# Layer 3's expert weights copied from memory to memory into one table of 128 rows and one of 48 rows per expert, and loaded from there

## The chip, the cores and the metric

The kernel runs on one core of a Trainium2 chip. TensorE (PE) multiplies matrices, VectorE (DVE), ScalarE (ACT) and GpSimd (POOL) do elementwise work, and SyncE (SP) issues transfers. ACT and POOL issue transfers too. Sixteen DMA engines, which all of these share, move the bytes. The metric is the device time of one execution in microseconds (us).

## The reference

Four layers work on 1,024 tokens of 256 channels (x is 4 x 256 x 256). Each layer does `x = x + ffn(cond(x))`. `cond` is a forward and a backward decay scan over each sequence, whose quotient is multiplied by `sigmoid(x)`. The feed-forward parts are mixtures of experts:

- layer 0: 8 experts, top 2, one 256 x 256 matrix each
- layer 1: 8 experts with capacity, gate, up and down matrices
- layer 2: 8 experts and a shared one, GELU
- layer 3: 60 experts, top 4, gate and up matrices of 176 x 256 and a down matrix of 256 x 176 per expert, beside a shared expert of width 704:

```
gu_e = x @ w13_e.T
h = jax.nn.silu(gu_e[:, :I]) * gu_e[:, I:]
return (acc + cw_e[:, None] * (h @ w2_e.T), None)
```

All data are float32. The expert weights of layer 3 are 60 x 528 KB, some 32 MB.

## The kernel before

Each engine has a program of its own, written out by hand, and semaphores tie them together. What stands first in an engine's code is issued first, so an instruction that can't proceed holds back all that stand behind it on its engine. In the names of transfers in a trace, `in_w` is any of the weight inputs with its number left out.

**Layers 0 to 2** hold the tokens as columns in SBUF. SP loads small weight chunks into `wring` (L319, L334), two or three ahead. DVE, POOL and ACT split or weigh operands and PE adds into `ps_acc`. Beside each layer's products DVE and POOL compute the scans of the next layer. Each layer begins on ACT with `input_sigmoid` (L711), which waits for `x_upd`, the sum from the layer before. In layer 2 the function `activate` (L763) takes a chunk's gate product from PSUM, and for the chunk after it splits weights (L730); PE waits for both.

**The zero fill.** Early in layer 0 ACT issues four transfers of 3,036 KB (L702) that fill `xs`, the memory in which the tokens of layer 3 are later gathered by expert.

**Layer 3** routes 4,096 token choices into at most 91 tiles of 128 rows, each of one expert. POOL scatters tokens to `xs` (L980), SP reads the list of tile experts, and then 91 tile steps follow. For tile `j`, SP loads the expert's gate and up weights (L352, 128 rows of 2,816 bytes) and its down weights (L353, 88 rows of 2,048 bytes, the two halves of 88 channels side by side) into one of `RING` = 8 slots of `arena`. A slot is refilled when PE has finished the tile that used it (`o_ps`). Tokens of two tiles come with one transfer (L361, 2 x 128 rows of 1,056 bytes), issued behind the weights in SP's program. PE transposes the tokens (L619), multiplies (L632), transposes the hidden rows in two parts of 88 channels (L640) and multiplies them by the down weights (L650). ACT and DVE split, activate and copy. POOL scatters the result by row to `y_out` (L986). At the end SP loads `y_out` back and DVE sums four rows per token.

Of the kernel before, what the change touches and what calls it, by code (L numbers as in the profile page):

```python
# [7 lines left out]
P = 128  # L8
F32 = mybir.dt.float32
# [9 lines left out]
B, T, C = 4, 256, 256  # L19
N = B * T  # L20
KC = C // P
# [6 lines left out]
I1 = 176  # L28
# [3 lines left out]
E3, K3 = 60, 4  # L32
ISH = 704
CH3 = -(-ISH // P)
IH = I1 // 2
MAXTILES = E3 + (K3 * N - E3) // P
XW = C + 8
NOTOK = K3 * N
# [4 lines left out]
XTILES = MAXTILES + MAXTILES % 2  # L43
# [6 lines left out]
def build(nc, t):  # L50
    xs = nc.dram_tensor("xs", (XTILES * P, XW), F32, kind="Internal").ap()
    y_out = nc.dram_tensor("y_out", (K3 * N, C), F32, kind="Internal").ap()
    with ExitStack() as ctx:
        def sb(name, shape, dt=F32):
            return ctx.enter_context(nc.sbuf_tensor(name, shape, dt))

        def sem(name):
            return ctx.enter_context(nc.semaphore(name))
# [4 lines left out]
        arena = sb("arena", [P, (6 + LAYERS) * LN])  # L63
# [7 lines left out]
        ident = sb("ident", [P, P])  # L71
# [76 lines left out]
        xg_lo = sb("xg_lo", [P, 2, C], F32R)  # L148
        sg3 = sb("sg3", [P, 2, I1])
        h3 = sb("h3", [P, 2, I1])  # L150
        hT3 = sb("hT3", [IH, 2, 2 * P])
        zrow = sb("zrow", [P, XW])


        y_ext = arena[:, 0:2 * TT * XW].rearrange("p (b k c) -> p b k c", b=2, c=XW)
        shw_at, ring_w = 6 * LN, KC * 2 * I1 + 2 * C
        shw = arena[:, shw_at:shw_at + CH3 * 3 * C].rearrange("p (j n) -> p j n", n=3 * C)
        ring_at = ([2 * TT * XW + n * ring_w for n in range(RING - 2)]
                   + [shw_at + CH3 * 3 * C + n * ring_w for n in range(2)])
        w13 = [arena[:, at:at + KC * 2 * I1] for at in ring_at]  # L160
        w2 = [arena[0:IH, at + KC * 2 * I1:at + ring_w] for at in ring_at]
        xg = arena[:, 0:XRING * XW].rearrange("p (r c) -> p r c", c=XW)
        o3 = scanbuf[:, 0:ORING * C].rearrange("p (r c) -> p r c", c=C)
        yk = arena[:, 0:TT * K3 * C].rearrange("p (k c n) -> p k c n", c=K3, n=C)
# [70 lines left out]
        idx_ready, xs_sent = sem("idx_ready"), [sem("xs_sent0"), sem("xs_sent1")]  # L235
        shw_in, sh_gu, sh_act, sh_h = sem("shw_in"), sem("sh_gu"), sem("sh_act"), sem("sh_h")
        sh_down, sh_x, sh_base = sem("sh_down"), sem("sh_x"), sem("sh_base")
        w_tile = [sem(f"w_tile{r}") for r in range(RING)]
        x_pair = [sem(f"x_pair{r}") for r in range(XRING // 2)]
        o_sent = [sem(f"o_sent{r}") for r in range(ORING)]  # L240
# [42 lines left out]
        def quarter(tile, c, h):  # L283
            return tile[:, c, h * HALF:(h + 1) * HALF]
# [8 lines left out]
        def _(sp):  # L293
# [13 lines left out]
            for part in range(3):  # L307
                r = part * GCOLS
                sp.dma_start(bias[r:r + E, 0, :], t["be"]).then_inc(bias_in, 16)
                sp.dma_start(bias[r:r + E + 1, 1, :], t["b2"]).then_inc(bias_in, 16)  # L310

            def load_chunks(f, src, width, chunks=None, used=None):

                used, per_chunk = (f.w_lo, 2) if used is None else used

                def body(j, slot):
                    if not (isinstance(j, int) and j < 2):
                        sp.wait_ge(used, per_chunk * (j - 1))
                    sp.dma_start(wring[:, slot, 0:width],  # L319
                                 src[bass.ds(j * P, P), :]).then_inc(f.w_in[slot], 16)  # L320
                if chunks is None:
                    over_pairs(sp, f.n, body)
                else:
                    for j in chunks:
                        body(j, j % 2)
# [20 lines left out]
            def load_weights(j):  # L346

                r = j % RING
                e = sp.value_load(te_row[0:1, j:j + 1], min_val=0, max_val=E3 - 1)
                if j >= RING:  # L350
                    sp.wait_ge(o_ps, j - (RING - 1))
                sp.dma_start(w13[r], t["w13"][bass.ds(e * P, P), :]).then_inc(w_tile[r], 16)  # L352
                sp.dma_start(w2[r], t["w2"][bass.ds(e * IH, IH), :]).then_inc(w_tile[r], 16)  # L353

            def load_x(j):

                r = j % XRING
                for n in (j - XRING, j + 1 - XRING):
                    if n >= 0:
                        sp.wait_ge(o_sent[n % ORING], 16 * (n // ORING) + 16)  # L360
                sp.dma_start(xg[:, r:r + 2, :], xs[j * P:(j + 2) * P, :].rearrange("(r p) c -> p r c", p=P)  # L361
                             ).then_inc(x_pair[r // 2], 16)

            for j in range(RING):
                load_weights(j)
            for b in range(2):
# [22 lines left out]
        def _(pe):  # L389
# [215 lines left out]

            xt_bank = [ps_acc[:, 0, 0:C], ps_acc[:, 0, HALF:HALF + C]]
            gu_bank = [ps_acc[:, 1, 0:2 * I1], ps_acc[:, 1, HALF:HALF + 2 * I1]]
            ht_bank = [ps_g[0:IH, 0:2 * P], ps_u[0:IH, 0:2 * P]]
            o_bank = [ps_w[:, 0:C], ps_m[:, 0:C]]

            def known(j, least):
# [23 lines left out]
            def turn_h(j, r):  # L635
                pe.wait_ge(h_sb, j + 1)
                if not known(j, 2):
                    pe.wait_ge(ht_sb, j - 1)
                for c in range(2):
                    last = nc.tensor.transpose(ht_bank[r % 2][:, c * P:(c + 1) * P],  # L640
                                               h3[:, r % 2, c * IH:(c + 1) * IH], ident[:, :])
                last.then_inc(ht_ps, 1)

            def down3(j, r, lap):
                pe.wait_ge(w_tile[r], 32 * lap + 32)
                pe.wait_ge(ht_sb, j + 1)
                if not known(j, 2):
                    pe.wait_ge(o_sb, j - 1)
                for c in range(2):
                    last = mm(o_bank[r % 2], hT3[:, r % 2, c * P:(c + 1) * P],  # L650
                              w2[r][:, c * C:(c + 1) * C], start=(c == 0), stop=(c == 1))
                last.then_inc(o_ps, 1)

            def tile_step(j, r, lap):
# [24 lines left out]
        def _(act):  # L679
# [14 lines left out]
            def exp_euk(l):  # L694
                act.wait_ge(ukmin, l + 1)
                fn(euk[:, l], euk[:, l], ACT.Exp).then_inc(euk_ready, 1)

            exp_euk(0)
            act.wait_ge(zrow_ready, 2)
            group = XTILES // 4  # L700
            for n in range(4):
                act.dma_start(xs[n * group * P:(n + 1) * group * P, :].rearrange("(j p) c -> p j c", p=P),  # L702
                              zrow[:, :].unsqueeze(1).broadcast_to([P, group, XW])).then_inc(xs_zero, 16)

            def input_sigmoid(l):
                if l == 0:
                    act.wait_ge(in_x, 16)
                for n, (c, h) in enumerate(QUARTERS):
                    if l:
                        act.wait_ge(x_upd, 4 * (l - 1) + n + 1)  # L710
                    fn(quarter(yT, c, h), quarter(xT, c, h), ACT.Sigmoid).then_inc(y_sig, 1)  # L711

            def softmax_exp(n, tile):
                act.wait_ge(exp_in, n)
# [2 lines left out]
            def copy_gT(l):  # L717
                for h in range(2):
                    act.wait_ge(gT_ps, 2 * l + h + 1)
                    nc.scalar.copy(gT[:, h * HALF:(h + 1) * HALF],  # L720
                                   ps_gates[h][:, 0:HALF]).then_inc(gT_ready, 1)
# [28 lines left out]
            def activate(l, f, func, bias_of, skip_u, width):  # L750
                def body(j, slot):
                    if bias_of:
                        nc.scalar.copy(b1_col[:, slot:slot + 1], b1[:, bass.ds(j, 1)]).then_inc(b1_ready, 1)
                    for h in range(2):
                        q = 2 * j + h
                        act.wait_ge(f.g_done, q + 1)
                        if not (isinstance(q, int) and q < 2):
                            act.wait_ge(f.p_ready if skip_u else f.u_read, q - 1)
                        kw = {}
                        if bias_of:  # L760
                            act.wait_ge(b1_ready, j + 1)
                            kw = {"bias": b1_col[:, slot:slot + 1]}
                        fn(act_h[:, h, :], ps_g[:, :], func, **kw).then_inc(f.g_read, 1)  # L763
                        if isinstance(q, int) and q == 0:
                            copy_gT(l)
                        if not (isinstance(j, int) and not 2 <= j + 1 < f.n):
                            if f is not f2 or h == 0:
                                split_w(f, j + 1, 1 - slot, width, h == 1)
                        if f is f2:
                            continue  # L770
                        act.wait_ge(f.p_ready, q + 1)
                        if not (isinstance(q, int) and q < 2):
                            act.wait_ge(f.h_used, q - 1)
                        nc.scalar.copy(hid[:, h, 0, :], prod_h[:, h, :]).then_inc(f.h_hi, 1)  # L774
                if f is f2:
                    for j in range(f.n):
                        body(j, j % 2)
                else:
                    over_pairs(act, f.n, body, last_peeled=True)
# [3 lines left out]
            copy_gT(0)  # L783
            for l in range(1, LAYERS):
                exp_euk(l)
            input_sigmoid(1)
            split_in(1, f1, 3 * C)
            softmax_exp(2, ex[:, :, 0:E + 2])
# [204 lines left out]
        def _(dve):  # L993
# [343 lines left out]
            softmax_out(E3, K3, 0, 4)  # L1337

            gu_bank = [ps_acc[:, 1, 0:2 * I1], ps_acc[:, 1, HALF:HALF + 2 * I1]]
            ht_bank = [ps_g[0:IH, 0:2 * P], ps_u[0:IH, 0:2 * P]]  # L1340

            xt_bank = [ps_acc[:, 0, 0:C], ps_acc[:, 0, HALF:HALF + C]]

# [123 lines left out]
```

## Time and profile before

| | |
|---|---|
| median of 3 runs | 718.1 us (712.44 to 721.27) |
| profiled execution | 718.5 us, span 716.7 us |
| PE busy | 583.7 us, 81% of the span |
| DVE busy | 540.6 us, 75% |
| POOL busy | 362.5 us, 51% |
| ACT busy | 267.0 us, 37% |
| DMA | 103.78 MB, mean 145 GB/s |

The shares are averages over stages with different limits. Layer 0 lasts to about 146 us, layer 1 to 273 us, layer 2 to 364 us, then comes layer 3's routing with the shared expert, from 440 to 688 us the tile steps, and at the end the sum. A DMA share is the mean busy share of the 16 engines in a stretch; packets that overlap can bring it over 1. `q1` is SP's DMA queue, `q10` ACT's, `q0` POOL's. An engine name with a q (SPq, ACTq) is its sequencer, and for a transfer such a row tells how long the issue took, not the transfer.

### The profile page before, as it was taken

The numbers are of one execution on the slowest core, as the hardware profiler recorded it, in microseconds if no ns is written. First come the engines' busy times: TensorE is split into PE (matmuls) and PEld (weight loads), VectorE is DVE, ScalarE is ACT, GpSimd is POOL, SyncE is SP. The second block draws the span as 40 slices with busy tenths as digits, with TensorE's granted clock in tenths as the row PEclk, the third lists the DMA queues.
The fourth block names the chain that finished last, engine by engine and source line by source line (L and its number), as shares of the span: only waits on it lengthen the run. The fifth ranks groups of instructions, "written<-read, shape, count | busy, mean of one in ns | idle before, by whom it ended". The sixth has DMA issues, their size and how long they took to land. (4 is left out here: it accounts for less than half of the span.)

```text
span 716.7 us, 9813 instructions
## 1 busy us (share of the span) xinstructions
PE 583.7 (81%) x2549; PEld 423.5 (59%) x2564; DVE 540.6 (75%) x984; ACT 267.0 (37%) x558; POOL 362.5 (51%) x339
## 2 busy tenths in 40 slices
PE   0675689959988997899989997988889889889980
PEld 0455233437766665455564466877778778777770
DVE  5999899987999986499968214767666777676738
ACT  5020400053322325222233124656555656666620
POOL 3530375442766633298801771656555566565530
PEclk9996699989999997799979998999999999999995
DMA  8990011111101110001030852998888889998625
GB/s 289 342 313 1 0 30 29 30 51 38 45 27 39 44 44 1 15 30 44 16 132 8 266 179 77 288 273 262 269 258 250 265 274 280 273 279 250 187 99 196
DMA packets 62313, 103.78 MB, mean 145 GB/s; under 512 B 9126, under 2 KB 34539, under 8 KB 62137
## 3 DMA queue, kind: packets, MB, share of 16 engines
q1 hardware_dynamic: 44521, 82.24, 37.4%
q10 hardware_dynamic: 11840, 12.44, 5.5%
q0 software_dynamic: 5904, 8.56, 3.6%
q8 instruction: 19, 0.31, 0.2%
q14 instruction: 29, 0.24, 0.1%
HBM read 81.18 MB, written 29.74 MB: 155 GB/s over the span
## 5 line engine op out<-in xcount | busy, mean ns | idle before, releaser
L986 POOL DMA_INDIRECT y_out<-scanbuf,arena x91 | 145.8, 1602 | 111.2 <-ACT scanbuf L848 79.0
L1347 DVE TENSOR_TENSOR w_lo<-arena,w_hi 128x704 fp32r<-128x704 f32 x91 | 81.2, 893 | 39.1 <-ACT w_hi L830 39.0
L1061 DVE TENSOR_TENSOR_SCAN scanbuf<-decay,arena 128x256 f32<-128x256 f32 (+1 forms) x128 | 109.1, 907 | 0.0
L830 ACT CAST w_hi<-arena 128x704 fp32r<-128x704 f32 x91 | 71.2, 782 | 0.0
L632 PE MATMUL ps_acc<-w_hi,xg_hi 128*128 128x352 f32 x182 | 67.7, 372 | 0.6 <-DVE xg_lo L1350 0.6
L619 PE MATMUL ps_acc<-ident,arena 128*128 128x128 f32 x182 | 37.8, 291 | 32.3 <-DMA arena<-xs 31.7
L632 PE MATMUL ps_acc<-w_lo,xg_hi 128*128 128x352 f32 x182 | 59.7, 328 | 0.0
L632 PE MATMUL ps_acc<-w_hi,xg_lo 128*128 128x352 f32 x182 | 59.6, 327 | 0.0
L464 PE MATMUL ps_acc<-work,wring 128*128 128x512 f32 x128 | 57.6, 594 | 0.5 <-issue 0.5
L1076 DVE RECIPROCAL scanbuf<-scanbuf 128x256 f32<-128x256 f32 x32 | 55.8, 1745 | 0.6
L650 PE MATMUL ps_w<-arena,hT 88*128 88x256 f32 x184 | 47.3, 379 | 0.6 <-issue 0.6
L650 PE MATMUL ps_m<-arena,hT 88*128 88x256 f32 x180 | 46.8, 382 | 0.6 <-issue 0.6
L619 PEld LDWEIGHTS ps_acc<-ident,arena 128*128 128x128 f32 x182 | 21.2, 143 | 43.0 <-DMA arena<-xs 38.7
L980 POOL DMA_INDIRECT xs<-arena,slot_i x32 | 31.9, 997 | 28.3 <-DVE slot_i L1328 17.5
L502 PE MATMUL ps_g<-y_hi,w_hi 128*128 128x512 f32 x84 | 41.8, 498 | 3.3 <-POOL y_lo L921 2.7
L1350 DVE TENSOR_TENSOR xg_lo<-ps_acc,xg_hi 128x256 fp32r<-128x256 f32 x91 | 38.2, 419 | 7.1 <-ACT xg_hi L832 6.7
L832 ACT CAST xg_hi<-ps_acc 128x256 fp32r<-128x256 f32 x91 | 34.0, 373 | 19.2 <-PE ps_acc L619 18.8
L1362 DVE TENSOR_TENSOR h<-sg,ps_acc 128x176 f32<-128x176 f32 x91 | 30.2, 332 | 14.0 <-ACT sg L843 13.5
L909 POOL TENSOR_TENSOR w_lo<-wring,w_hi 128x512 fp32r<-128x512 f32 (+1 forms) x22 | 22.5, 1028 | 35.7 <-ACT w_hi L736 35.7
L843 ACT ACTIVATE sg<-ps_acc 128x176 f32<-128x176 f32 x91 | 28.9, 317 | 29.2 <-PE ps_acc L632 25.5
L890 POOL TENSOR_TENSOR scanbuf<-scanbuf 128x256 f32<-128x256 f32 x24 | 25.2, 1052 | 28.5 <-DVE scanbuf L1061 28.5
L774 ACT CAST hid<-work 128x512 fp32r<-128x512 f32 x22 | 13.7, 622 | 68.8 <-DVE work L1223 68.8
(208 smaller groups left out, 1367.4 us busy)
## 6 DMA issues: line engine op xcount, KB each, us to landing
arena<-in_w SPq DMA_DIRECT2D x91, 352.0 KB
arena<-in_w SPq DMA_DIRECT2D x91, 176.0 KB
xs<-zrow ACTq DMA_DIRECT2D x4, 3036.0 KB, 21.9
arena<-xs SPq DMA_DIRECT2D x46, 264.0 KB, 4.9
wring<-in_w_l SPq DMA_DIRECT2D x11, 384.0 KB, 3.1
arena<-y_out SPq DMA_DIRECT2D x8, 512.0 KB, 6.9
wring<-in_w_l SPq DMA_DIRECT2D x10, 256.0 KB, 2.7
arena<-in_w_sh SPq DMA_DIRECT2D x1, 2304.0 KB, 9.2
```

The costliest lines, as they stand in the source:

```text
L464: last = mm(quarter(ps_acc, c, h), wring[:, slot, k * C + c * P:k * C + (c + 1) * P], hid0[:, h, k, :], start=False, stop=(k == KC - 1 and ...
L502: last = mm(ps[:, :], w, x, start=(k == 0 and n == 0), stop=(k == KC - 1 and n == 2))
L619: last = nc.tensor.transpose(xt_bank[r % 2][:, c * P:(c + 1) * P], xg[:, j % XRING, c * P:(c + 1) * P], ident[:, :])
L632: last = mm(gu_bank[r % 2], x, w, start=(c == 0 and n == 0), stop=(c == KC - 1 and n == 2))
L650: last = mm(o_bank[r % 2], hT3[:, r % 2, c * P:(c + 1) * P], w2[r][:, c * C:(c + 1) * C], start=(c == 0), stop=(c == 1))
L830: nc.scalar.copy(w13_hi[:, r % 2, :], w13[r]).then_inc(wt_hi, 1)
L832: nc.scalar.copy(xg_hi[:, r % 2, :], xt_bank[r % 2]).then_inc(xt_sb, 1)
L986: nc.gpsimd.indirect_dma_start(y_out, bass.IndirectOffsetOnAxis(ap=xg[:, j % XRING, C:C + 1].bitcast(I32), axis=0), o3[:, j % ORING, :], N ...
L1061: v.tensor_tensor_scan(out, dec, seg(src, s), 0.0, ALU.mult, ALU.add).then_inc(scan_step, 1)
L1076: v.reciprocal(rden[:, par, :], rden[:, par, :]).then_inc(m_step, 1)
L1347: v.tensor_tensor(w13_lo[:, r % 2, :], w13[r], w13_hi[:, r % 2, :].bitcast(F32), ALU.subtract).then_inc(wt_lo, 1)
L1350: v.tensor_tensor(xg_lo[:, r % 2, :], xt_bank[r % 2], xg_hi[:, r % 2, :].bitcast(F32), ALU.subtract).then_inc(xt_lo, 1)
```

## The change

- Two tables are added in memory. `w3` has 128 rows of 3,840 bytes per expert: gate and up weights, and beside them the first 128 of the 176 down rows. `w3b` has the other 48 down rows of 1,024 bytes.
- A function `relay(g)` on ACT copies four experts from the inputs to the tables with four memory-to-memory transfers. There are 15 groups. Seven are issued in layer 0, behind the last `exp_euk`; eight in layer 2, one per chunk, behind the first activation of the chunk.
- SP waits for all 60 relay transfers (`w3_out`) before the first `load_weights`. It then loads 128 rows of 3,840 bytes and 48 rows of 1,024 bytes per tile, where it loaded 128 and 88 rows.
- The zero fill moves from ACT to SP, ahead of layer 0's weight loads.
- The hidden rows are cut at 128 and 48 channels instead of 88 and 88. The tables that DVE copies (`hT3`) have 128 partitions, not 88.

```diff
+    w3 = nc.dram_tensor("w3", (E3 * P, KC * 2 * I1 + C), F32, kind="Internal").ap()
+    w3b = nc.dram_tensor("w3b", (E3 * IB, C), F32, kind="Internal").ap()
...
+            sp.wait_ge(zrow_ready, 2)
+            group = XTILES // 4
+            for n in range(4):
+                sp.dma_start(xs[n * group * P:(n + 1) * group * P, :].rearrange("(j p) c -> p j c", p=P),
+                             zrow[:, :].unsqueeze(1).broadcast_to([P, group, XW])).then_inc(xs_zero, 16)
+
             def load_chunks(f, src, width, chunks=None, used=None):
...
-                sp.dma_start(w13[r], t["w13"][bass.ds(e * P, P), :]).then_inc(w_tile[r], 16)
-                sp.dma_start(w2[r], t["w2"][bass.ds(e * IH, IH), :]).then_inc(w_tile[r], 16)
+                sp.dma_start(w3_tile[r], w3[bass.ds(e * P, P), :]).then_inc(w_tile[r], 16)
+                sp.dma_start(w2[r][1], w3b[bass.ds(e * IB, IB), :]).then_inc(w_tile[r], 16)
...
+            sp.wait_ge(w3_out, 16 * 4 * (E3 // W3GROUP))
             for j in range(RING):
                 load_weights(j)
...
                 for c in range(2):
-                    last = nc.tensor.transpose(ht_bank[r % 2][:, c * P:(c + 1) * P],
-                                               h3[:, r % 2, c * IH:(c + 1) * IH], ident[:, :])
+                    rows = P if c == 0 else IB
+                    last = nc.tensor.transpose(ht_bank[r % 2][0:rows, c * P:(c + 1) * P],
+                                               h3[:, r % 2, c * P:c * P + rows], ident[:, :])
...
-            act.wait_ge(zrow_ready, 2)
-            group = XTILES // 4
-            for n in range(4):
-                act.dma_start(xs[n * group * P:(n + 1) * group * P, :].rearrange("(j p) c -> p j c", p=P),
-                              zrow[:, :].unsqueeze(1).broadcast_to([P, group, XW])).then_inc(xs_zero, 16)
...
+            w13_e = t["w13"].rearrange("(e p) n -> e p n", p=P)
+            w2_e = t["w2"].rearrange("(e i) n -> e i n", i=IH)
+            w3_e = w3.rearrange("(e p) n -> e p n", p=P)
+            w3b_e = w3b.rearrange("(e i) n -> e i n", i=IB)
+            down_at = KC * 2 * I1
+
+            def relay(g):
+
+                es = slice(g * W3GROUP, (g + 1) * W3GROUP)
+                act.dma_start(w3_e[es, :, 0:down_at], w13_e[es, :, :]).then_inc(w3_out, 16)
+                act.dma_start(w3_e[es, 0:IH, down_at:], w2_e[es, :, 0:C]).then_inc(w3_out, 16)
+                act.dma_start(w3_e[es, IH:P, down_at:], w2_e[es, 0:P - IH, C:]).then_inc(w3_out, 16)
+                act.dma_start(w3b_e[es, :, :], w2_e[es, P - IH:IH, C:]).then_inc(w3_out, 16)
...
+                        if f is f2 and h == 0 and EARLY3 + j < E3 // W3GROUP:
+                            relay(EARLY3 + j)
...
+            for g in range(EARLY3):
+                relay(g)
             input_sigmoid(1)
```

`W3GROUP` is 4, `EARLY3` is 7, `IB` is 48.

Three places show how the instructions stand now. The first is ACT in layer 0, between the exponentials of `exp_euk` and layer 1's sigmoid. Before:

```order
15 L720 COPY gT<-ps_m 128x512
16 L696 ACTIVATE arena<-arena 128x2048 x3
17 L711 ACT_TABLE_LOAD
18 L711 ACTIVATE yT<-xT 128x512 x4
19 L736 CAST w_hi<-wring 128x512
```

The same place now (the four transfers of one relay, of which seven such groups stand in a row):

```order
14 L745 COPY gT<-ps_m 128x512
15 L713 ACTIVATE arena<-arena 128x2048 x3
16 L733 DMA w<-in_w 512x704
17 L734 DMA w<-in_w 4x88x256
18 L735 DMA w<-in_w 4x40x256
19 L736 DMA w3b<-in_w 192x1x256
```

Twenty-eight transfers now stand ahead of layer 1's sigmoid on ACT. The shape printed is that of the destination.

The second place is ACT in layer 2, the third and fourth activation with the weight split between them. Before:

```order
84 L763 ACTIVATE work<-ps_g,b_col 128x512
85 L753 COPY b_col<-b 128x1
86 L763 ACTIVATE work<-ps_g,b_col 128x512
87 L730 CAST w_hi<-wring 128x256
88 L763 ACTIVATE work<-ps_g,b_col 128x512
```

Now:

```order
112 L778 COPY b_col<-b 128x1
113 L788 ACTIVATE work<-ps_g,b_col 128x512
114 L733 DMA w<-in_w 512x704
115 L734 DMA w<-in_w 4x88x256
116 L735 DMA w<-in_w 4x40x256
117 L736 DMA w3b<-in_w 192x1x256
118 L755 CAST w_hi<-wring 128x256
119 L788 ACTIVATE work<-ps_g,b_col 128x512
```

The weight split and the next activation stand behind a relay in eight chunks of the ten.

The third place is SP at its first loads of layer 0's weights, where the zero fill now stands ahead:

```order
22 L318 DMA bias<-in_b 9x256
23 L323 DMA xs<-zrow 128x23x264 [waits zrow_ready]
24 L323 DMA xs<-zrow 128x23x264 x3
25 L333 DMA wring<-in_we 128x512 x2
```

Before, the two `wring` transfers followed the bias directly, and the four of `xs` stood on ACT.

## Rows read from the trace of the kernel before

**Rows 1.** `windows`: stretch, duration, busy us (instructions) by engine, clock, DMA share, GB/s.
```profile
16.00:50.00 34.00, 22.93 (x76) 17.80 (x77) 33.49 (x42) 5.36 (x7) 15.03 (x16) 0.90 1.09 342
52.00:54.00 2.00, 0.34 (x2) 0.32 (x3) 2.00 (x5) 0.00 (x0) 0.00 (x0) 1.00 0.17 53
83.00:146.00 63.00, 58.37 (x141) 24.22 (x141) 59.57 (x66) 3.54 (x3) 38.14 (x48) 1.00 0.09 25
285.00:360.00 75.00, 70.22 (x229) 39.96 (x235) 62.19 (x85) 17.96 (x40) 52.30 (x59) 0.94 0.09 25
550.00:600.00 50.00, 43.47 (x259) 38.02 (x258) 34.97 (x73) 30.94 (x74) 29.58 (x19) 1.00 0.89 269
```

**Rows 2.** The chain of waits, 513 to 530 us: start us, us, what.
```profile
513.35 5.38 DMA arena<-xs
518.78 0.44 PE ps_acc L619 x2
519.22 0.97 PE ps_acc L632 x6
520.18 0.88 PE ps_m L650 x4
...
522.28 1.50 POOL y_out L986
...
524.54 5.35 DMA y_out<-scanbuf,arena
```

**Rows 3.** Timeline of PE, first and last tile's first product: start us, us, engine, line.
```profile
440.34 0.63 PE L632 MATMUL ps_acc<-w_hi,xg_hi 128*128 128x352 f32 x1 [0.59 <-DVE xg_lo L1350]
...
681.01 0.41 PE L632 MATMUL ps_acc<-w_hi,xg_hi 128*128 128x352 f32 x1
...
683.27 0.40 PE L632 MATMUL ps_acc<-w_hi,xg_hi 128*128 128x352 f32 x1
```

**Rows 4.** DMA queues of the whole span: packets, MB, share of 16 engines.
```profile
q1 hardware_dynamic: 44521, 82.24, 37.4%
q10 hardware_dynamic: 11840, 12.44, 5.5%
```

**Rows 5.** DMA queue of POOL from 550 to 600 us: packets, MB, share.
```profile
q0 software_dynamic: 887, 1.06, 6.6%
```

**Rows 6.** Timeline of ACT's sequencer, the zero fill.
```profile
14.70 0.40 ACTq L702 DMA_DIRECT2D xs<-zrow  x1
...
29.75 9.01 ACTq L702 DMA_DIRECT2D xs<-zrow  x1
38.78 1.28 ACT L711 ACT_TABLE_LOAD   x1 [22.18 <-issue]
```

**Rows 7.** Timeline of ACT, end of layer 0.
```profile
83.35 1.91 ACT L696 ACTIVATE arena<-arena 128x2048 f32<-128x2048 f32 x1
85.28 1.28 ACT L711 ACT_TABLE_LOAD   x1
146.25 1.23 ACT L711 ACTIVATE yT<-xT 128x512 f32<-128x512 f32 x2 [59.69 <-DVE xT L1099]
```

**Rows 8.** Timeline of ACT in layer 2.
```profile
291.43 0.59 ACT L720 COPY gT<-ps_m 128x512 bf16<-128x512 bf16 x1
...
334.48 0.69 ACT L763 ACTIVATE work<-ps_g,b_col 128x512 f32<-128x512 f32 x1 [2.57 <-PE ps_g L502]
...
341.54 0.69 ACT L763 ACTIVATE work<-ps_g,b_col 128x512 f32<-128x512 f32 x1 [2.58 <-PE ps_g L502]
```

**Rows 9.** Timeline of SP's sequencer.
```profile
11.82 0.83 SPq L319 DMA_DIRECT2D wring<-in_we  x2
...
397.23 0.36 SPq L352 DMA_DIRECT2D arena<-in_w  x1
```

**Rows 10.** One line of the program, PE's first use of `wring`: duration ns min/median/max, first and last start us.
```profile
L464 PE MATMUL ps_acc<-work,wring x128: 592/592/668, 83.9 to 148.0; 128*128 128x512 f32 x128
```

**Rows 11.** One line, DVE's copy of the hidden rows.
```profile
L1368 DVE COPY hT<-ps_g x46: 413/420/421, 445.2 to 687.5; 88x256 f32<-88x256 f32 x46
```

More of the change, by code:

```diff
@@ L35 @@
 IH = I1 // 2
+IB = I1 - P
+W3GROUP = 4
+EARLY3 = 7
 MAXTILES = E3 + (K3 * N - E3) // P
@@ L150, in build @@
         h3 = sb("h3", [P, 2, I1])
-        hT3 = sb("hT3", [IH, 2, 2 * P])
+        hT3 = sb("hT3", [P, 2, 2 * P])
         zrow = sb("zrow", [P, XW])
@@ L156, in build @@
         shw_at, ring_w = 6 * LN, KC * 2 * I1 + 2 * C
+        w3_w = KC * 2 * I1 + C
         shw = arena[:, shw_at:shw_at + CH3 * 3 * C].rearrange("p (j n) -> p j n", n=3 * C)
@@ L160, in build @@
         w13 = [arena[:, at:at + KC * 2 * I1] for at in ring_at]
-        w2 = [arena[0:IH, at + KC * 2 * I1:at + ring_w] for at in ring_at]
+        w3_tile = [arena[:, at:at + w3_w] for at in ring_at]
+        w2 = [(arena[:, at + KC * 2 * I1:at + w3_w], arena[0:IB, at + w3_w:at + ring_w]) for at in ring_at]
         xg = arena[:, 0:XRING * XW].rearrange("p (r c) -> p r c", c=XW)
@@ L237, in build @@
         sh_down, sh_x, sh_base = sem("sh_down"), sem("sh_x"), sem("sh_base")
+        w3_out = sem("w3_out")
         w_tile = [sem(f"w_tile{r}") for r in range(RING)]
@@ L607, in _ @@
             gu_bank = [ps_acc[:, 1, 0:2 * I1], ps_acc[:, 1, HALF:HALF + 2 * I1]]
-            ht_bank = [ps_g[0:IH, 0:2 * P], ps_u[0:IH, 0:2 * P]]
+            ht_bank = [ps_g[:, 0:2 * P], ps_u[:, 0:2 * P]]
             o_bank = [ps_w[:, 0:C], ps_m[:, 0:C]]
@@ L649, in down3 @@
                 for c in range(2):
-                    last = mm(o_bank[r % 2], hT3[:, r % 2, c * P:(c + 1) * P],
-                              w2[r][:, c * C:(c + 1) * C], start=(c == 0), stop=(c == 1))
+                    rows = P if c == 0 else IB
+                    last = mm(o_bank[r % 2], hT3[0:rows, r % 2, c * P:(c + 1) * P],
+                              w2[r][c], start=(c == 0), stop=(c == 1))
                 last.then_inc(o_ps, 1)
@@ L1339, in _ @@
             gu_bank = [ps_acc[:, 1, 0:2 * I1], ps_acc[:, 1, HALF:HALF + 2 * I1]]
-            ht_bank = [ps_g[0:IH, 0:2 * P], ps_u[0:IH, 0:2 * P]]
+            ht_bank = [ps_g[:, 0:2 * P], ps_u[:, 0:2 * P]]
             xt_bank = [ps_acc[:, 0, 0:C], ps_acc[:, 0, HALF:HALF + C]]
```

## The prediction, made before the changed kernel ran

> **What bounds the kernel now.** I read the stretches first, then the chain of waits, then single timelines. In layers 0 and 2 the 16 DMA engines are nearly idle: share 0.09, 25 GB/s, while DVE and PE are busy nine tenths [rows 1]. In the tile steps the share is 0.89 at 269 GB/s [rows 1], and the chain of waits there alternates between a token transfer of 5.4 us, one tile of PE and a result scatter of 5.4 us [rows 2]. Two tiles run without a wait 2.26 us apart (681.01 to 683.27), but 90 steps take 242.9 us (440.34 to 683.27), 2.70 us each [rows 3]. So some 0.44 us per tile, 40 us in all, is waiting for DMA.
>
> **Which DMA engines do that work.** SP's queue held 44,521 packets [rows 4]. Counted in the code, SP's transfers have 40,316 rows of data: 128 for each of 46 plain loads (5,888), 51 of the bias, 768, 128 and 1 for the shared weights and the tile list, 91 x 128 and 91 x 88 expert rows, 46 x 256 token rows, and 8 x 128 and 4 x 256 at the end. That leaves 4,205 closing packets. ACT's queue shows what these are: 4 x 2,944 data rows and 64 more make its 11,840 [rows 4], 16 per transfer. 197 of SP's transfers have an outermost count of 128, so 3,152; the bias loads of 8 and 9 rows and the tile list take 51 and 1, if a transfer of 8 rows closes 8 times. What is left, 1,001, is 91 x 11. So the 88-row loads ran on 11 engines, not 16: the outermost count is dealt out in equal parts to the largest number of engines, up to 16, that divides it. Eleven engines therefore carry, per tile, 8 rows of 2,816 bytes, 8 of 2,048, 8 of 1,056, and 3.6 KB of scatter (1.06 MB in 50 us [rows 5], over 18.5 tiles and 16 engines): 50.9 KB in 2.70 us, 18.9 GB/s. The other five carry 34.5 KB. The share expected from that, (11 + 5 x 0.68) / 16 = 0.90, is the measured 0.89. The Trainium skill, DMA: Bandwidth & Descriptors, in its section on why a DMA increments its semaphore by 16, gives that rule, with the slowest dimension of both sides counting; by that rule, the trace agrees.
>
> **What the new loads save.** 128 and 48 rows both divide by 16. Each engine then carries 8 x 3,840 + 3 x 1,024 + 8,448 + 3,600 = 45.8 KB per tile. At 18.9 GB/s that is 2.42 us. The zero fill ran at 342 GB/s, 21.4 per engine [rows 1], which gives 2.14, under PE's 2.26. I take the middle of 2.26 and 2.42, 2.34: 90 x 0.36 = **32 us saved**, bounds 25 and 40. If this cover goes, PE's own pitch is next.
>
> **What the relays cost ACT.** An issuer is held when too much is outstanding. The zero fill puts 184 rows and a closing packet on each engine, four times, 740 packets. ACT's first issue took 0.40 us, the last 9.01, and ended at 38.76 [rows 6]. The fill ended at about 52.3 us (53 GB/s over 2 us is 0.3 us of work [rows 1]); 13.5 us at 342 GB/s are 273 packets per engine still outstanding when the last was accepted. So ACT goes on once no more than about 273 packets per engine are left.
>
> A relay of four experts has as outermost counts 512 for the gate and up weights, and 4 on one side or both for the three down transfers (4 x 88, 4 x 40, 4 x 48). By the divisor rule read above the first goes to 16 engines, 32 rows and a closer each. The other three go to 4 engines, 88, 40 and 48 rows of 1,024 bytes and 3 closers each. So four engines get 212 packets and 270 KB per relay, the other twelve 33 packets and 90 KB. 273 packets are 1.29 relays.
>
> How long do four engines take for 270 KB? No transfer of before goes from memory to memory. At the tile steps' 18.9 GB/s, the row with reads and writes mixed, it is 14.3 us; at the fill's 21.4, 12.6 us; if one engine read (14.3) and wrote (12.6) in turn, 26.9 us. I take **T = 14.3** as the nearest row and keep 12.6 and 26.9. The skill's same page, under Latency and other measured facts, has copies between memory tensors at up to 214 GB/s over 16 engines; that would be T = 20 and, by the formula below, some 832 us. No row here shows it.
>
> *Seven relays in layer 0.* They start at 83.35, when the last exponential does, and ACT next has work at 146.25 [rows 7]. ACT is free when 7 - 1.29 = 5.71 relays have drained, plus five weight chunks of SP on the same engines at 0.9 us (8 x 2,048 bytes): 83.35 + 81.7 + 4.5 = 169.5, **23 us late**. The 59.7 us that ACT idled cover the rest. Nothing covers the lateness: x's sigmoid gates layer 1's input, its router and all behind.
>
> *Eight relays in layer 2.* The first stands behind the copies that end at 292.0. Chunks are 7.06 us apart (334.48 to 341.54), and ACT passes the eighth relay's place at 342.2 [rows 8]. Eight relays in 50 us are wanted and a relay takes 14.3, so the queue never runs empty, and ACT leaves the eighth when 6.71 have drained: 292.0 + 96.0 + 5.4 (six chunks) = 393.4, **51 us late**. Queued behind each relay on ACT are the next chunk's weight split and the next activation, for which PE waits, then DVE behind PE.
>
> In one formula the lateness is 12.42 T - 103.2.
>
> **Edits at nothing.** SP's new wait: the relays are all drained 18 us (1.29 T) after the eighth was accepted, by about 435 us on the new clock, and SP reaches its first expert load at 397.2 [rows 9] plus 74 us. Were it late, every microsecond would count. The zero fill on SP: the fill takes some 37 us from 12 us on, and the two first chunks of layer 0 now land behind it at about 50 us instead of 15, SP being held until then; PE uses them first at 83.9 [rows 9, 10]. ACT's 24 us that become free there were spent ahead of an idle stretch. DVE's copy of hidden rows goes by columns, 256 per row, 420 ns [rows 11], and so do PE's products; cutting 88 and 88 into 128 and 48 leaves the columns.
>
> **Sum.** 718.5 + 23 + 51 - 32 = **761 us**. The profiled execution's 718.5 is 0.4 over the median of the runs, which I let stand.
>
> **The rivals.**
> - *The relays spread over all 16 engines*, if source and destination are taken as flat rows (4 x 88 = 352 divides by 16). For it: the first relay transfer was merged to 512 rows. Against: the others' steps between experts differ from those between rows on one side, which stays a count of 4. Then a relay is 80 packets and 135 KB per engine, 7.1 us: ACT is free at 83 + 3.6 x 7.1 = 109 in layer 0, and at 292 + 4.6 x 7.1 = 325 in layer 2, both in time. The change is then faster, 718.5 - 32 = 686 us. It decides at the divisor of the down transfers. Chance 0.12.
> - *Four engines, but quick.* With twelve idle, four may run above the 21.4 GB/s each that sixteen reached together. At T = 12.0 (22.5 GB/s) the sum is 733, at 10.9 no change, at 10 707. Chance 0.15.
> - *Four engines, and reading and writing cost each other time.* T over 18: above 807 us; midway, at T = 20.6, 839; at 26.9, 917. Nothing in the profile has both halves in memory. Chance 0.20, half of it above 839.
> - *My forecast*, T from 12 to 18 around 14.3: 733 to 807. Chance 0.53.
>
> **Numbers.** 761 is the likeliest. The range goes from 705, into the quick case, to 839; it leaves out the spread case and the upper half of the slow one, some two in ten. Two per cent, about what a measurement of this kernel can tell, is 14 us. Faster (below 704): the spread case and a little of the quick one, 0.15. Within: most of the quick case, 0.14. Slower: 0.71.
>
> **What would show it.** On ACT's sequencer: relay issues of several microseconds each, the sigmoid of layer 1 at about 170 us, and idle time of ACT "issue" ahead of it. In layer 2: chunks some 14 us apart instead of 7. In the tile steps: pitch 2.34 us, DMA share well over 0.89 if the engines still bind, and SP's queue with 16 closing packets per 48-row load. If ACT's relays are issued in under a microsecond, the divisor or the 273 packets are wrong. If the pitch stays at 2.7 us, it was not the eleven engines that bound the tiles, and the result would be 32 us worse.

## The result: 8% slower, most of it on ScalarE in layers 0 and 2, and nothing back in the tile steps

The changed kernel takes 777.0 us (median, 768.6 to 778.7) against 719.3 for the kernel before, a ratio of 1.081 with an interval of 1.075 to 1.088. The forecast was 761, with a range of 705 to 839.

Read stage by stage, the 58.7 us between the spans (716.7 and 775.4) lie as follows. The starts are those of ACT's first sigmoid of a layer, and of the activation `sg` of the first and the last tile.

| | before | after | lost in the stage |
|---|---|---|---|
| layer 1's sigmoid | 146.25 | 161.16 | 14.9 |
| layer 2's sigmoid, ahead of the relays | 273.93 | 291.42 | 2.6 |
| layer 3's sigmoid | 364.07 | 419.59 | 38.0 |
| first tile | 442.5 | 498.3 | 0.3 |
| last tile | 684.5 | 739.1 | -1.2 |
| end | 716.7 | 775.4 | 4.1 |

So the relays cost 53 us in the two stages that hold them. In the tile steps, where 32 us were to come back, 1.2 did. The 4.1 us at the end lie behind the last tile, where the same products ran at a lower granted clock. The first row below is the changed kernel, the second the kernel before at the same place (stretch, duration, PE, PEld, DVE, ACT, POOL busy, clock, DMA share, GB/s):

```profile
743.00:750.00 7.00, 6.77 (x17) 4.71 (x18) 0.13 (x1) 0.37 (x1) 1.97 (x2) 0.52 0.01 0
688.00:694.00 6.00, 6.00 (x30) 5.26 (x31) 0.48 (x1) 0.74 (x2) 1.97 (x2) 1.00 0.09 6
```

The kernels of e4 and e10 below have such a stretch there too and those of e1 and e9 don't, so what brings it is open.

The issues on ACT's sequencer, from the timeline of the changed kernel (start us, how long the issue took), are those of the last relay in layer 0:

```profile
146.32 1.91 ACTq L733 DMA_DIRECT2D w<-in_w  x1
148.26 1.73 ACTq L734 DMA_DIRECT2D w<-in_w  x1
150.01 7.47 ACTq L735 DMA_DIRECT2D w<-in_w  x1
157.51 2.31 ACTq L736 DMA_DIRECT2D w3b<-in_w  x1
159.86 1.28 ACT L722 ACT_TABLE_LOAD   x1 [74.19 <-issue]
161.16 1.15 ACT L722 ACTIVATE yT<-xT 128x512 f32<-128x512 f32 x2
```

In [rows 7] the sigmoid followed 59.7 us of waiting for DVE; now ACT comes late, and the idle time ahead of it is called "issue". The seven relays begin at 79.63 and the last three start at 122.89, 134.78 and 146.32: a relay takes 12 us. In layer 2 the same shows in each chunk (timeline of ACT and its sequencer):

```profile
380.63 0.69 ACT L788 ACTIVATE work<-ps_g,b_col 128x512 f32<-128x512 f32 x1 [3.17 <-PE ps_g L517]
380.64 0.58 ACTq L733 DMA_DIRECT2D w<-in_w  x1
381.25 0.65 ACTq L734 DMA_DIRECT2D w<-in_w  x1
381.93 3.44 ACTq L735 DMA_DIRECT2D w<-in_w  x1
385.40 2.43 ACTq L736 DMA_DIRECT2D w3b<-in_w  x1
387.92 0.40 ACT L755 CAST w_hi<-wring 128x256 fp32r<-128x256 f32 x1 [6.60 <-issue]
388.23 0.68 ACT L788 ACTIVATE work<-ps_g,b_col 128x512 f32<-128x512 f32 x1
```

The weight split of the next chunk waits for four issues, and PE for the split. From 356.59 to 380.63, two chunks, are 24.0 us: 12 us each instead of 7.06 [rows 8].

The DMA queues of the page (packets, MB, share) confirm how the relays were dealt out:

```profile
q1 hardware_dynamic: 53176, 94.68, 38.2%
q10 hardware_dynamic: 18660, 32.44, 12.1%
```

Fifteen relays have 15 x 1,216 = 18,240 data rows. The other 420 packets are 15 x 28: 16 closing packets for the merged transfer and 4 for each of the three down transfers. The down transfers ran on 4 engines. SP's queue comes out in the same way at 16 closing packets for each load of 48 rows, as the prediction had it: 48,452 data rows (with the zero fill in them) and 4,724 closing packets.

In the tile steps (498 to 740 us) three quarters of the chain of waits are now PE's. The pitch of two tiles that wait for nothing has grown. PE's weight loads of the changed kernel (start us, us, line, tile, rows*columns) show where:

```profile
651.08 0.35 PEld L667 LDWEIGHTS ps_m<-arena,hT 128*128 128x128 f32 x2
651.75 0.29 PEld L667 LDWEIGHTS ps_m<-arena,hT 48*128 48x128 f32 x2 [0.33 <-issue]
652.38 0.17 PEld L656 LDWEIGHTS ps_g<-ident,h 128*128 128x128 f32 x2 [0.33 <-DVE h L1391]
652.55 0.25 PEld L634 LDWEIGHTS ps_acc<-ident,arena 128*128 128x128 f32 x2
652.77 0.19 PEld L647 LDWEIGHTS ps_acc<-w_hi,xg_hi 128*128 128x128 f32 x1
...
655.38 0.19 PEld L647 LDWEIGHTS ps_acc<-w_hi,xg_hi 128*128 128x128 f32 x1
```

Ahead of the first load of 48 rows and ahead of the first load of 128 rows behind it, the weight loader stands idle for 0.33 us. The other loads of this tile follow one another without a gap, while the products in front of them still run. One tile takes 2.61 us (652.77 to 655.38) where [rows 3] has 2.26, so of the 0.66 us of the two gaps the tile grows by 0.35. The product itself shows it too: by form, 48 rows have a mean of 429 ns and 128 rows 379.

### The profile page after: what moved, and what is told of

Read it like the earlier page. It is cut to its first block and busy times, and to the rows that moved or that the text cites. A ratio compares the mean times of both kernels' runs of the same rounds, so it can differ in the third digit from the quotient of the medians.

```text
span 775.4 us, 9874 instructions
## 1 busy us (share of the span) xinstructions
PE 625.9 (81%) x2549; PEld 419.1 (54%) x2564; DVE 537.0 (69%) x984; ACT 264.5 (34%) x558; POOL 356.0 (46%) x339
## 5 line engine op out<-in xcount | busy, mean ns | idle before, releaser
L1090 DVE TENSOR_TENSOR_SCAN scanbuf<-decay,arena 128x256 f32<-128x256 f32 (+1 forms) x128 | 103.2, 861 | 0.0
L1252 DVE TENSOR_TENSOR work<-work,ps_w 128x512 f32<-128x512 f32 x42 | 28.8, 685 | 54.8 <-ACT work L788 51.2
L479 PE MATMUL ps_acc<-work,wring 128*128 128x512 f32 x128 | 57.6, 595 | 0.6 <-issue 0.6
L667 PE MATMUL ps_w<-arena,hT 128*128 128x256 f32 (+1 forms) x184 | 57.2, 410 | 0.6 <-issue 0.6
L667 PE MATMUL ps_m<-arena,hT 128*128 128x256 f32 (+1 forms) x180 | 55.0, 404 | 0.6 <-issue 0.6
L938 POOL TENSOR_TENSOR w_lo<-wring,w_hi 128x512 fp32r<-128x512 f32 (+1 forms) x22 | 22.5, 1028 | 49.2 <-ACT w_hi L761 49.2
L933 POOL TENSOR_TENSOR w_lo<-wring,w_hi 128x256 fp32r<-128x256 f32 x10 | 7.9, 786 | 77.8 <-ACT w_hi L755 77.8
L517 PEld LDWEIGHTS ps_g<-y_hi,w_hi 128*128 128x128 f32 x84 | 17.3, 206 | 45.1 <-ACT w_hi L755 36.5
L495 PE MATMUL ps_acc<-work,wring 128*128 128x512 f32 x80 | 38.5, 607 | 0.5 <-issue 0.2
L667 PEld LDWEIGHTS ps_w<-arena,hT 128*128 128x128 f32 (+1 forms) x184 | 30.0, 189 | 16.4 <-issue 16.4
```

Source lines behind the costliest of these rows:

```text
L479: last = mm(quarter(ps_acc, c, h), wring[:, slot, k * C + c * P:k * C + (c + 1) * P], hid0[:, h, k, :], start=False, stop=(k == KC - 1 and ...
L495: last = mm(quarter(ps_acc, c, h), wring2[:, j % 3, off + c * P:off + (c + 1) * P], prod_h[:, h, :], start=False, stop=last_one)
L517: last = mm(ps[:, :], w, x, start=(k == 0 and n == 0), stop=(k == KC - 1 and n == 2))
L667: last = mm(o_bank[r % 2], hT3[0:rows, r % 2, c * P:(c + 1) * P], w2[r][c], start=(c == 0), stop=(c == 1))
L1090: v.tensor_tensor_scan(out, dec, seg(src, s), 0.0, ALU.mult, ALU.add).then_inc(scan_step, 1)
```

## The experiments

Each run is timed beside the kernel before, whose median was 717 to 720 us. "Pitch" is (last start - first start) / 90 of `sg` in the tile steps: 2.69 us in the kernel before, 2.68 in the changed one. Against the kernel before, at a limit of 2%, e6 and e9 are faster, e5 and e11 are unclear, and e1 to e4, e7, e10 and e12 are the same; e8 ran once. So differences of a few microseconds are read together with the pitch and the waits. e1 to e4 were timed on one chip, e5 to e8 on a second and e9 to e12 on a third; between chips the ratios are what compares.

### Where the tiles' 32 us went: the tables as inputs

Three kernels take the tables as inputs, laid out before the launch, and have no relays. They differ in where the hidden rows are cut (`CUT` is 128, 112 or 96; the table of 128 rows has zeros below the cut).

```diff
-    w3 = nc.dram_tensor("w3", (E3 * P, KC * 2 * I1 + C), F32, kind="Internal").ap()
-    w3b = nc.dram_tensor("w3b", (E3 * IB, C), F32, kind="Internal").ap()
+    w3, w3b = t["w3"], t["w3b"]
...
-            sp.wait_ge(w3_out, 16 * 4 * (E3 // W3GROUP))
...
-            for g in range(EARLY3):
-                relay(g)
...
+CUT = 128
+IB = I1 - CUT
...
-                    rows = P if c == 0 else IB
+                    rows = CUT if c == 0 else IB
```

> The two tables are inputs, laid out before the kernel starts; there are no relays and no wait for them. Loads of 128 and 48 rows, products over 128 and 48 rows and the zero fill on SP are as in the changed kernel. Theory P (PE pays at each step from 128 rows to 48 and back): the unblocked pitch stays at 2.61 us, the mean near 2.68 us against 2.70 before, so the total is about 717 us, a saving of 2 us instead of 32. Rival R (the relays leave something behind that slows the tile steps, the memory layout or the traffic): without them the pitch is 2.34 us and the total 686 us.

Measured: 720.7 us, ratio 1.0025 (0.999 to 1.006), pitch 2.69 us. Theory P holds, and the relays leave nothing behind in the tile steps.

> As e1_table_input_128, but the hidden rows are cut at 112 and 64. Theory P in its form 'the second product uses 64 rows or fewer, which is another arrangement of the array': pitch 2.61 us unblocked and 717 us in total, as with 48. Rival P' (only a count like 48, that is no power of two, costs it): the pitch falls to 2.4 to 2.5 us and the total to 693 to 702 us. The Trainium skill, TensorEngine Tiling (Array Packing), Key Properties, has it that a change of tiling mode drains the engine, and that 64 rows are a mode of their own; by that rule it is 717.

Measured: 722.9 us, ratio 1.005 (1.001 to 1.008), pitch 2.73 us, with the same 0.33 us gaps ahead of the loads of 64 rows and of the transposes:

```profile
604.24 0.29 PEld L666 LDWEIGHTS ps_m<-arena,hT 64*128 64x128 f32 x2 [0.33 <-issue]
604.86 0.16 PEld L655 LDWEIGHTS ps_g<-ident,h 128*112 128x112 f32 x2 [0.33 <-DVE h L1372]
```

The tile around them takes 2.60 us (602.64 to 605.24, first load of L646). So 64 rows cost what 48 do. The Trainium skill (TensorEngine Tiling (Array Packing), Key Properties) has the rule that a change of tiling mode drains the engine. These gaps agree with it if products over 64 rows or fewer count as another mode; the traces show the idle weight loader, not the reason for it.

> As e1_table_input_128, but the hidden rows are cut at 96 and 80, both over 64 and both divisible by 16; each DMA engine carries 47.9 KB per tile (8 x 3840, 5 x 1024, 8448, 3600). Theory P: PE's floor is 2.26 us again, and DMA sets the pitch, 47.9 KB at 18.9 GB/s = 2.53 us, so 718.5 - 90 x 0.17 = 703 us, down to 691 us at 20 GB/s. Rival P'' (any two unequal row counts cost PE 0.35 us): 2.61 us unblocked, 717 us. If neither the engines nor PE bound the tiles, 718 us.

Measured: 713.7 us, ratio 0.995 (0.992 to 0.999), pitch 2.60 us. The gaps are gone, as the weight loads show:

```profile
549.53 0.78 PEld L666 LDWEIGHTS ps_m<-arena,hT 96*128 96x128 f32 x4
550.34 0.34 PEld L655 LDWEIGHTS ps_g<-ident,h 128*96 128x96 f32 x2
550.67 0.25 PEld L633 LDWEIGHTS ps_acc<-ident,arena 128*128 128x128 f32 x2
550.89 0.19 PEld L646 LDWEIGHTS ps_acc<-w_hi,xg_hi 128*128 128x128 f32 x1
```

From 548.61 (the same line's load one tile earlier) to 550.89 are 2.28 us. 96 and 80 cost nothing, though they are unequal. Against e1, timed beside it, this run is 7 us shorter: so much does the cut at 128 and 48 cost where the tokens still come late. But the total missed 703 by 11 us: PE got its time back and then waited for tokens (its weight loader 21.4 us between 500 and 650 us, where the kernel of e1 had 7.2). Something other than the engines' bytes held the tiles.

### Whether the tiles wait for bytes or for the request

In the kernel before, the tokens of tiles j - 2 and j - 1 are asked for behind the weights of tile j, and those wait for tile j - 7. The next run asks four tiles earlier; the ring of 16 token slots has the room.

```diff
-            for j in range(0, RING - 2, 2):
+            for j in range(0, RING + 2, 2):
                 load_x(j)
...
-                if j % 2 == 0:
-                    load_x(j - 2)
+                if j % 2 == 0 and j + 2 < MAXTILES:
+                    load_x(j + 2)
```

> The kernel before, with each token transfer issued four tiles earlier: five pairs ahead of the loop, then tiles j + 2 and j + 3 behind the weights of tile j where it was j - 2 and j - 1. Loads, rows and bytes are unchanged, 88 rows on eleven engines included. Theory B (the eleven engines' throughput, 50.9 KB per tile at 18.9 GB/s, set the 2.69 us): the tiles then wait for weights instead of tokens, pitch 2.69 us, total 718 us. Theory L (the tokens are asked for only when tile j - 7 is done, and the 5 us until they land are longer than the 2 steps of PE left until they are used; the engines had room): the pitch falls towards PE's 2.26 us or what 50.9 KB take at 21.4 GB/s, 2.38 us, total 690 us, waits for arena<-xs gone.

Measured: 708.8 us, ratio 0.989 (0.979 to 0.999), pitch 2.57 us. It lies between the two. The waits for tokens are gone and waits for weights stand in their place, as the chain of waits of this run shows (start us, us, what):

```profile
562.12 11.72 DMA arena<-in_w
573.86 0.79 ACT w_hi L830
...
578.77 10.64 DMA arena<-in_w
```

Both theories were half right. The token request was the wait that ended last, and 0.12 us per tile behind it stood the weight loads. On eleven engines, 50.9 KB in 2.57 us are 19.8 GB/s each, at a mean DMA share of 0.95. That it was the uneven split that held them isn't shown by this run, and e11 below speaks against it.

> e3_table_input_96 with the tokens issued four tiles earlier. Theory B: e3 had 2.60 us where 47.9 KB at 18.9 GB/s are 2.53; nothing changes, 711 to 714 us. Theory L: e3 waited for tokens; 47.9 KB at 21.4 GB/s are 2.24 us and PE's floor is 2.26, so pitch 2.3 us, total 714 - 90 x 0.3 = 687 us.

Measured: 681.5 us, ratio 0.949 (0.940 to 0.957), pitch 2.26 us. This is the fastest version. Its stretch from 520 to 640 us (duration, PE, PEld, DVE, ACT, POOL busy, clock, DMA share, GB/s) has no idle PE:

```profile
520.00:640.00 120.00, 120.00 (x742) 110.72 (x741) 97.02 (x212) 86.71 (x213) 85.88 (x53) 1.00 1.02 330
```

The tokens alone gave 0.12 us per tile (e5), the table alone 0.09 (e3), both together 0.43: each one hid the other's gain.

> e1_table_input_128 with the tokens issued four tiles earlier: no DMA wait should be left, so that the cut at 128 and 48 stands alone against the cut at 96 and 80 of e6. Theory P: PE's pitch is 2.61 us in every tile where e6 has 2.26, total 681 + 90 x 0.35 = 713 us. If the cut cost PE only when it ran late, 681 to 690 us.

Measured: 715.1 us, ratio 0.997 (0.994 to 1.000), pitch 2.59 us. With PE busy without a gap in both,

```profile
520.00:640.00 120.00, 120.00 (x645) 89.23 (x645) 87.18 (x185) 75.67 (x184) 74.88 (x47) 1.00 0.89 281
```

the cut at 128 and 48 costs 0.33 us per tile against 96 and 80. The totals are 33.7 us apart (715.1 to 681.5). In the profiled executions the tile steps are 30 us apart, and what follows the last tile 4, where the granted clock was 0.82 and then 0.69 from 676 to 690 us. PE reads as busy in these rows while it waits for its weights, so only the count of instructions tells: 645 against 742 products in the same 120 us.

> The kernel before with the down weights padded to 96 rows per expert before the kernel starts, and 96 rows loaded (16 engines, 6 rows of 2048 bytes each) instead of 88 (11 engines, 8 each). PE still uses 88 and 88 rows. The fullest engine carries 22.5 + 12.3 + 8.4 + 3.6 = 46.8 KB per tile instead of 50.9, all engines together 9% more of down weights. Theory B: 46.8 / 18.9 = 2.48 us, total 718 - 90 x 0.21 = 699 us. Theory L: the tokens land only a little sooner, pitch 2.6 us as in e3, 710 us. If the split over engines doesn't matter: 718 us or more.

```diff
+IHP = 96
...
-                sp.dma_start(w2[r], t["w2"][bass.ds(e * IH, IH), :]).then_inc(w_tile[r], 16)
+                sp.dma_start(w2[r], t["w2"][bass.ds(e * IHP, IHP), :]).then_inc(w_tile[r], 16)
```

Measured: 714.0 us, ratio 0.993 (0.989 to 0.998), pitch 2.59 us. The pitch is theory L's; the total is 4 us above its 710 and 15 above theory B's 699.

> e7_down_rows_padded_96 with the tokens issued four tiles earlier: no tables, no relays, 88 and 88 rows on PE. The fullest engine carries 46.8 KB per tile; e6 moved 47.9 KB in 2.26 us. So the pitch is PE's 2.26 us and the total 718 - 90 x 0.43 = 680 us. If the eleven-engine split were not what bound e5, this run would be at e5's 709 us.

Measured: 706.0 us, ratio 0.984 (0.979 to 0.989), pitch 2.56 us. This one missed by 26 us. By the expectation's own test it stands at e5's time (2.56 and 2.57 us per tile), so with the tokens asked for early, making the split even gained nothing. The engines are full, but move less:

```profile
520.00:640.00 120.00, 108.58 (x633) 95.55 (x634) 83.11 (x182) 74.73 (x180) 44.87 (x45) 1.00 1.04 287
```

A DMA share of 1.04 at 287 GB/s stands here against 1.02 at 330 in e6. Between 500 and 660 us the chain waits for `arena<-in_w` 10.2 to 11.9 us at a time. Bytes per engine are nearly the same (46.8 and 47.9 KB per tile). What differs is the shape: 96 rows of 2,048 bytes and 128 of 2,816 here, 80 of 1,024 and 128 of 3,840 there. Whether the row lengths make the difference stays open; no run varied them alone. With it stays open what limits e5: if it is the same thing as here, the eleven engines had no part of their own in it.

### What the relays cost, and whether it was the four engines

> The changed kernel with the three down transfers of a relay written with the row as the outermost dimension, so that 88, 40 and 48 rows are dealt to 11, 8 and 16 engines instead of 4. Same bytes, same places, same issuing points. Theory D (the divisor of the outermost count, and about 273 packets per engine outstanding, hold ACT): the busiest engines get 32 rows of 2816 bytes and 64 of 1024, 32 x 131 ns + 64 x 46 ns = 7.1 us per relay instead of 12; ACT is free at about 110 us in layer 0 and in time in layer 2; the 15 and 38 us of lateness go, total 777 - 53 = 724 us, and most relay issues of layer 2 take under 1 us. Rival M (copies from memory to memory hold ACT or the bus whatever their spread): still above 760 us.

One of the three edits; the other two are alike:

```diff
-                act.dma_start(w3_e[es, 0:IH, down_at:], w2_e[es, :, 0:C]).then_inc(w3_out, 16)
+                act.dma_start(w3_e[es, 0:IH, down_at:].rearrange("e i n -> i e n"),
+                              w2_e[es, :, 0:C].rearrange("e i n -> i e n")).then_inc(w3_out, 16)
```

Measured: 723.2 us, ratio 1.008 (1.004 to 1.012). Theory D had 724. Moving one dimension outward, with the same bytes from the same place to the same place, takes away 54 of the 58 us, and layer 3's sigmoid starts at 363.40, where the kernel before has 364.07. ACT's timeline at the end of layer 0 reads:

```profile
119.79 2.16 ACTq L737 DMA_DIRECT2D w<-in_w  x1
121.98 1.11 ACTq L739 DMA_DIRECT2D w3b<-in_w  x1
123.12 1.28 ACT L723 ACT_TABLE_LOAD   x1 [38.55 <-issue]
145.56 1.23 ACT L723 ACTIVATE yT<-xT 128x512 f32<-128x512 f32 x2 [21.15 <-DVE xT L1132]
```

A relay takes 6.7 us (109.14 to 115.82; the two before it 7.3 and 6.7), ACT is free 21 us before it is needed and again waits for DVE. The page of this run has

```profile
q10 hardware_dynamic: 19035, 32.44, 13.3%
```

18,240 data rows and 795 = 15 x 53 closing packets. That is 16 + 11 + 10 + 16: 40 rows go to 10 engines, not 8 as the expectation said, the largest count up to 16 that divides 40. What is left over e1 is 2.5 us (723.2 to 720.7); the profiled execution of this run loses 3 us against e1's behind the last tile, at a granted clock of 0.52 from 686 to 693 us. No run issued the relays of the changed kernel from SP, which computes nothing.

The label of the next run says more than it holds: its tokens are issued where they were.

> e4_relay_rows_first with the hidden rows cut at 96 and 80 (tables of 128 and 80 rows), so that the kernel makes its tables itself and PE never uses fewer than 65 rows. Tokens are issued where they were. Theory P with L: as e3, 714 us, plus the 2 to 3 us that the relays cost in e4 over e1, so 716 us.

Measured once, without a comparison: 719.2 us, pitch 2.63 us, 3 us over the 716.

> All three mended in the changed kernel: relays with the row outermost, hidden rows cut at 96 and 80, tokens issued four tiles earlier. The tables are made by the kernel. e6 with tables as inputs had 681 us; the relays cost e4 2.6 us over e1, so about 684 us. If the relays' place in memory made a difference to the loads, it would be over 690 us.

Measured: 686.2 us, ratio 0.958 (0.954 to 0.962), pitch 2.27 us. With the row outermost in the relays, the cut at 96 and 80 and the tokens four tiles early, the kernel that makes its own tables beats both given kernels by 4% and more, and stands 5 us behind the one that gets them as inputs.

> The kernel before with the zero fill moved from ACT to SP alone. All theories: no difference, 718 us; the first products of layer 0 start at 84 us as before.

Measured: 718.1 us, ratio 1.0015 (0.999 to 1.005); the first product of layer 0 starts at 84.0. The fill's move costs nothing, as costed.

## Why the prediction was right, and the steps of it that failed

The direction, the place of the loss and its mechanism were right: three of four transfers of a relay on four engines, shown by the closing packets; ACT held at the issue; the sigmoids of layers 1 and 3 late by it, which e4 takes away. SP's new wait, the fill and DVE's copy cost nothing. That 777 lies only 16 us from 761 is partly luck, as two large errors cancel: up to layer 3's sigmoid the relays cost 18.5 us less than forecast (55.5, not 74), the tile steps gave back 31 less (1.2, not 32), and 4 us at the end were not in the sum.

- **The time of a relay, T.** Costed 14.3 us, measured about 12.0: the starts of the second and the seventh relay, 86.39 and 146.32, are five relays apart. That is 22.5 GB/s for each of the four engines, above the tile steps' 18.9 and the fill's 21.4. By the formula T alone made the relays 29 us too dear. It is also the very T = 12.0 of the rival "four engines, but quick", priced at 733 us; the 44 us from there to 777 are the saving that didn't come, the next step, and the end.
- **What may be outstanding when the last issue is accepted.** Costed 273 packets per engine. After ACT's last issue of layer 0 ended, its queue had these packets left (queue rows from 159.8 to 180 us: packets, MB, share):

```profile
q10 hardware_dynamic: 635, 0.64, 8.9%
```

  They average 1,008 bytes, so they are rows of the down transfers. On four engines that is 159 each, 0.75 of a relay instead of 1.29. With T = 12.0, 6.25 relays drained and the five chunks of SP at 4.5 us, a start at 79.6 gives 159.1; ACT's table load began at 159.86. The start itself, 79.63 and not 83.35, was the second small miss: the transfers were issued while the exponentials still ran. From 308.85, where the first issue of layer 2 starts, the same figures give 401.3 for the end of the last, which was 400.3. Why fewer were outstanding here than in the zero fill stays open. So the lateness was 14.9 instead of 23 us in layer 0, and 40.6 more up to layer 3's sigmoid instead of 51. Of these, 2.6 fell in layer 1, where PE's 32 router products ran at the lower of the two granted clocks after PE had stood idle for 14 us behind the late sigmoid. In the changed kernel (timeline of PE, then two stretches):

```profile
163.17 7.00 PE L414 MATMUL ps_m<-routers,yT 128*128 128x8 f32 x32 [14.19 <-DVE yT L1133]
160.00:166.00 6.00, 2.83 (x14) 2.84 (x14) 3.78 (x6) 4.55 (x8) 0.38 (x1) 0.50 0.27 96
166.00:170.00 4.00, 4.00 (x20) 4.00 (x20) 0.00 (x0) 3.97 (x7) 0.90 (x1) 0.50 0.03 12
```

  and in the kernel before, where the clock was 1.00 from 145 to 151 us and 0.89 to 155:

```profile
148.42 1.85 PE L399 MATMUL ps_m<-routers,yT 128*128 128x8 f32 x16
151.35 1.95 PE L399 MATMUL ps_m<-routers,yT 128*128 128x8 f32 x16 [1.08 <-DVE yT L1104]
```

- **That 128 and 48 rows leave PE's time as it was, as the columns stay.** This step failed outright. It was costed at nothing; the cut takes a tile that waits for nothing from 2.26 to 2.61 us. Where nothing else holds the tiles that is 30 us (e10 against e6), and where the tokens come late, as in the changed kernel, 7 us (e1 against e3). With 2.61 us as PE's own pitch, the forecast 2.34 was out of reach whatever the loads did.
- **That the eleven engines bound the tile steps, and even loads give back 32 us.** This failed too. The chain in [rows 2] was read as bandwidth, because the DMA share fitted eleven full engines. It was first the request: e3, with all engines even and PE at 2.28, was 2.60 us and waited for tokens; e5, with only the request moved, gained 0.12 us. Even loads alone gave 0.10 us per tile (e7) and behind the moved request nothing (e11). So without the cut's cost the saving would still have been 5 to 9 us and not 32, and the share of 0.89 against 0.90 expected proved less than it seemed to. The prediction had named the sign, a pitch that stays at 2.7 us and a result 32 us worse. The sign came, and relays cheaper than costed hid it in the total.

Of the rivals, the spread over 16 engines put 7.1 us on a relay. e4, on ten to sixteen engines, measured 6.7 to 7.3, but the changed kernel isn't that case. The case in which reading and writing cost each other time did not show: T came out under one pass at the tile steps' rate.

## What to carry to other kernels

Write a transfer so that the outermost dimension on both sides divides by 16, and count closing packets in the queue rows to see on how many engines it ran. An issuer that also computes is held by its fullest engine, so a copy that looks free in bytes is paid in that engine's program. Before costing a saving in bytes, move the request of the transfer that ends the chain; and when a contraction is cut in two, cut it so that neither part is small: 48 and 64 rows beside more paid here, 80 and 96 did not.

## What the runs showed of the hardware

- A product over 48 or 64 rows between products over more costs the weight loader 0.33 us of idleness on entry and 0.33 on exit, and a tile of 2.26 us some 0.35 us. 88 and 88, or 96 and 80, cost none.
- In the changed kernel and in e10 PE reads 98 to 100% busy in the tile steps while it loses a third of a microsecond per tile in this way; the count of products in a stretch shows it, the busy time does not.
- Two kernels at a full DMA share moved 287 and 330 GB/s. The busy share did not tell which of them was held by its loads: e11 waited for them, e6 did not.
